# Value products of differential attention in fewer, longer groups, with the row-maximum scores spread anew

## The edit

The value product of a block of keys now does both banks of queries in one go, and blocks 4 and 5, and 6 and 7, stand together; the side scores stand before, between and behind the two scores of a block. Two late blocks share a slot of `probs`. The sums are turned into `ps_o` rather than `ps_x`, after the first score of the next pair. Normalised tokens are stored to DRAM in the first stage and loaded back for the scatter, which GpSimd starts earlier in the pair; the first stage writes the turned tokens straight into `xT`, without a copy by DMA.

```diff
-SIDE = {0: (0, 1, 0, 0), 1: (1, 1, 2, 1), 2: (1, 1, 1, 1), 3: (1, 1, 1, 1), 4: (1, 1, 2, 2), 5: (1, 1, 0, 1),
-        6: (1, 0, 0, 0)}
-WIDE_FROM = sum(sum(SIDE.get(c, ())) for c in range(QB // 2))
-WIDE_TO = WIDE_FROM + 8
-BANK = [(m - WIDE_FROM) % 4 if WIDE_FROM <= m < WIDE_TO else m % 2 for m in range(NPART)]
+SIDE = {0: (0, 2, 1), 1: (1, 1, 1), 2: (2, 0, 2), 3: (2, 0, 2), 4: (2, 0, 2), 5: (2, 0, 2), 6: (2, 0, 0)}
+WIDE_FROM = sum(sum(SIDE[c]) for c in range(QB // 2)) + SIDE[QB // 2][0] + SIDE[QB // 2][1]
+WIDE_TO = NPART
+BANK = [(m - WIDE_FROM + 2) % 4 if WIDE_FROM <= m < WIDE_TO else m % 2 for m in range(NPART)]
+VALUES = {1: (0,), 2: (1,), 3: (2,), 4: (3,), 6: (4, 5), 7: (6, 7)}
...
+            sp.wait_ge(xn_done, g + 1)
             if loads:
-                sp.wait_ge(xn_done, g + 1)
-                sp.dma_start(x_in[:, p], x_tiles[bass.ds(g + 2, 1)].rearrange("g p t d -> (g p) t d")
-                             ).then_inc(x_loaded[p], 16)
-            sp.wait_ge(lo_done, g + 1)
-            sp.dma_start(xT[:, :, :, bass.ds(g * GRP, GRP)].bitcast(F32), turned[:, p].bitcast(F32)
-                         ).then_inc(kept[p], 16)
+                sp.dma_start(x_in[:, p], x_tiles[g + 2]).then_inc(x_loaded[p], 16)
+            sp.dma_start(xn_tiles[g], xn[:, p]).then_inc(xn_saved[p], 16)
...
+        def probs_at(c, h):
+            if c < QB // 2:
+                return (2 * c + h) % NP, c * P, S
+            return (c // 2 - 2) * 2 + h, c * P - GRP * (c % 2), S - GRP * (c % 2)
+        def probs_free(n, c):
+            return QB * n + {0: -2, 1: 0, 2: 1, 3: 2, 4: 3, 5: 3, 6: 4, 7: 4}[c]
...
         def step(n, p, adds=True, splits=True, stages=True, clears=()):
+            take_rows(n, p)
             for c in range(QB):
                 for h in range(2):
                     cut_diagonal(n, c, h)
-                if c == 3:
-                    finish_token(n, p)
-                if c >= QB - TOP_K:
-                    scatter_token(n, p, c - (QB - TOP_K))
+                if c < 2:
+                    scatter_token(n, p, c)
...
+            for k in range(2, TOP_K):
+                scatter_token(n, p, k)
...
             if m == 0:
                 pe.wait_ge(stacked, 192 * (n + 1))
-                if isinstance(n, int) and n == 1:
-                    pe.wait_ge(max_turned, 1)
-                elif not isinstance(n, int) or n > 1:
-                    pe.wait_ge(ob_done, n - 1)
+            if m == 1:
+                wait(pe, max_turned, n)
...
-        def value(n, p, c, bank):
-            q0, q1 = max(c * P, bank * GRP), (bank + 1) * GRP
...
+        def value(n, p, c):
+            if c == 0:
+                pe.wait_ge(v_staged, n + 1)
+                wait(pe, ob_done, n)
+            pe.wait_ge(cut, NSTEP * n + 2 * c + 2)
+            for bank in range(c * P // GRP, 2):
+                q0, q1 = max(c * P, bank * GRP), (bank + 1) * GRP
+                for h in range(2):
+                    at, first, _ = probs_at(c, h)
+                    first += q0 - c * P
+                    last = nc.tensor.matmul(ps_o[h * 64:(h + 1) * 64, q0:q1], v_ones[:, p, c, :],
+                                            probs[:, at, first:first + q1 - q0], start=(c == 0),
+                                            stop=(c * P + P >= q1))
+            last.then_inc(pv_done, 1)
...
         def turn_out(n):
             pe.wait_ge(o_copied, n + 1)
-            if isinstance(n, int) and n == NPAIR - 1:
-                pe.wait_ge(ob_done, n)
-            else:
-                pe.wait_ge(max_turned, n + 2)
             for i in range(QB):
-                last = nc.tensor.transpose(ps_x[:, i * P:(i + 1) * P], o_raw[:, i * P:(i + 1) * P], ident[:])
+                last = nc.tensor.transpose(ps_o[:, i * P:(i + 1) * P], o_raw[:, i * P:(i + 1) * P], ident[:])
...
             for c in range(QB):
-                after = SIDE.get(c, (0, 0, 0, 0))
-                for h in range(2):
-                    score(n, p, c, h)
-                    some(after[h])
+                before, between, behind = SIDE.get(c, (0, 0, 0))
+                some(before)
+                score(n, p, c, 0)
+                if c == 0 and turns:
+                    turn_out(n - 1)
+                some(between)
+                score(n, p, c, 1)
+                some(behind)
                 if c == PROJECT_AT and projects:
                     project(n + 3, 0, range(0, DC // 2))
-                if c > 0:
-                    for bank in range(2):
-                        value(n, p, c - 1, bank)
-                        some(after[2 + bank])
-            if sides:
-                turn_max(n + 1, (p + 1) % NB)
-            if projects:
-                project(n + 3, 0, range(DC // 2, DC))
-            value(n, p, QB - 1, 1)
+                if c == QB - 1:
+                    if sides:
+                        turn_max(n + 1, (p + 1) % NB)
+                    if projects:
+                        project(n + 3, 0, range(DC // 2, DC))
+                for v in VALUES.get(c, ()):
+                    value(n, p, v)
             if projects:
                 project(n + 3, 1)
-            turn_out(n)
```

More of the change, by code:

```diff
@@ L72, in build @@
     slot_out = nc.dram_tensor("slot_results", (NROW, D), F32, kind="Internal").ap()
+    xn_dram = nc.dram_tensor("tokens_normed", (T, D), F32, kind="Internal").ap()
     with ExitStack() as whole:
@@ L100, in build @@
         x_tiles = x.rearrange("b (g t p) d -> (b g) p t d", p=P, t=GT)
-        x_rows = x.rearrange("b (t p) d -> (b t) p d", p=P)
+        xn_rows = xn_dram.rearrange("(t p) d -> t p d", p=P)
         out_tiles = out.rearrange("b (g t p) d -> (b g) p t d", p=P, t=GT)
@@ L115, in build @@
                     project_tokens(nc, ctx, x_tiles, (lq1, lk1, lq2, lk2), wvT, wr, xT, v_all, scores_r, ident,
-                                   lam_sum, rms_eps, wqk, pair_weights, mean_std)
+                                   lam_sum, rms_eps, wqk, pair_weights, mean_std,
+                                   xn_dram.rearrange("(g t p) d -> g p t d", p=P, t=GT))
                 with ExitStack() as ctx:
@@ L121, in build @@
                           (woT, we1, we3, we2, ws1, ws3, ws2), w_raw, wo_raw, raw_loaded, wo_loaded, xg, xg_loaded,
-                          o_free, x_rows, mean_std, rows, slots, scattered,
+                          o_free, xn_rows, rows, slots, scattered,
                           blank, padded)
@@ L130, in project_tokens @@
 def project_tokens(nc, ctx, x_tiles, lams, wvT, wr, xT, v_all, scores_r, ident, lam_sum, rms_eps, wqk,
-                   pair_weights, mean_std):
+                   pair_weights, mean_std, xn_tiles):
     sb = lambda n, s, d=F32: ctx.enter_context(nc.sbuf_tensor(n, s, d))
@@ L140, in project_tokens @@
     std = sb("std", [P, NT])
-    turned = sb("turned", [P, 2, 2, DC, GRP], F32R)
     wv_raw = sb("wv_raw", [P, DC, NV])
@@ L159, in project_tokens @@
         "xt_in_psum", "hi_done", "lo_done", "v_in_psum", "v_copied", "r_copied"))
-    kept = [sem(f"kept{i}") for i in range(2)]
+    xn_saved = [sem(f"xn_saved{i}") for i in range(2)]
     lam_a, lam_b = sem("lam_a"), sem("lam_b")
@@ L194, in _ @@
         for p in range(2):
-            sp.wait_ge(kept[p], 16 * (NG // 2))
+            sp.wait_ge(xn_saved[p], 16 * (NG // 2))
     @block.gpsimd
@@ L220, in normalise @@
             dve.wait_ge(rstd_done, g + 1)
-            if not (isinstance(g, int) and g < 2):
+            if g >= 2:
                 dve.wait_ge(xt_in_psum, g - 1)
+                dve.wait_ge(xn_saved[p], 16 * (g // 2))
             for t in range(GT):
@@ L230, in low_part @@
             dve.wait_ge(hi_done, g + 1)
-            nc.vector.tensor_tensor(turned[:, p, 1], ps_t[p][:], turned[:, p, 0].bitcast(F32), ALU.subtract
+            nc.vector.tensor_tensor(xT[:, 1, :, g * GRP:(g + 1) * GRP], ps_t[p][:],
+                                    xT[:, 0, :, g * GRP:(g + 1) * GRP].bitcast(F32), ALU.subtract
                                     ).then_inc(lo_done, 1)
@@ L278, in high_part @@
             act.wait_ge(xt_in_psum, g + 1)
-            if not isinstance(g, int) or g >= 2:
-                act.wait_ge(kept[p], 16 * (g // 2))
-            nc.scalar.activation(turned[:, p, 0], ps_t[p][:], ACT.Copy).then_inc(hi_done, 1)
+            nc.scalar.activation(xT[:, 0, :, g * GRP:(g + 1) * GRP], ps_t[p][:], ACT.Copy).then_inc(hi_done, 1)
         def values_out(g):
@@ L327, in values @@
             for t in range(GT):
-                cols = slice(t * P, (t + 1) * P)
+                cols = slice(g * GRP + t * P, g * GRP + (t + 1) * P)
                 n = 0
@@ L332, in values @@
                         n += 1
-                        last = nc.tensor.matmul(ps_v[:, t, 0:NV], turned[:, p, a, c, cols], b[:, c, :],
+                        last = nc.tensor.matmul(ps_v[:, t, 0:NV], xT[:, a, c, cols], b[:, c, :],
                                                 start=(n == 1), stop=(n == 3 * DC))
```

(44 more changed lines are left out.)

## The computation

```python
xn = _layernorm(x)                       # x: (4, 1024, 256)
# attention: 8 heads, two score maps each (query/key width 32), causal
attn = softmax(scores + causal, axis=-1)
attn = attn[:, :nh] - attn[:, nh:] * lmbda
out = einsum('bhqk,bhkd->bhqd', attn, v) # then an RMS norm of groups of 4, and wo
# feed-forward: 16 experts, 4 of them per token, and a shared expert
x = x + attention(xn) + feed_forward(xn)
```

## The kernel as it stood

| what | us |
|---|---|
| median of 3 runs | 1416.11 (1414.44 to 1416.69) |
| profiled execution, its own time | 1413.97 |
| span of the profile | 1412.2 |
| TensorE (PE) busy | 1259.2 (89%) |
| VectorE (DVE) busy | 879.3 (62%) |
| ScalarE (ACT) busy | 611.8 (43%) |
| GpSimd (POOL) busy | 534.5 (38%) |

### Profiler output for the unedited kernel

One profiled execution on the slowest core, in us unless ns is written; L12 is line 12 of the kernel. 1 busy time (PEld: TensorE's weight loads), 2 busy tenths in 40 slices (PEclk: granted clock), 3 DMA queues, 4 the chain that ended last, 5 costly groups with the idle time before them and its releaser, 6 DMA issues. The chain is left out here.

```text
span 1412.2 us, 22716 instructions
## 1 busy us (share of the span) xinstructions
PE 1259.2 (89%) x6756; PEld 808.6 (57%) x6756; DVE 879.3 (62%) x2312; ACT 611.8 (43%) x1061; POOL 534.5 (38%) x993
## 2 busy tenths in 40 slices
PE   5527999999999999999999999893898999999985
PEld 4424454444544544544544544442887888888874
DVE  7675666666666666666666666535545444478875
ACT  3203444444343444444443443344556555445441
POOL 0010544544534444445445344552000000177775
PEclk9857999999999999999999999995999999999997
DMA  6616345344354353453443443565445455346673
GB/s 218 211 25 161 86 106 124 90 115 111 96 121 102 94 125 97 104 127 89 112 117 91 120 105 87 160 207 181 146 160 168 158 167 162 119 151 232 211 239 100
DMA packets 155782, 190.55 MB, mean 135 GB/s; under 512 B 50193, under 2 KB 111121, under 8 KB 154641
## 3 DMA queue, kind: packets, MB, share of 16 engines
q1 hardware_dynamic: 142608, 153.44, 39.5%
q0 software_dynamic: 13056, 35.67, 7.8%
HBM read 73.43 MB, written 56.62 MB: 92 GB/s over the span
## 5 line engine op out<-in xcount | busy, mean ns | idle before, releaser
L936 ACT ACTIVATE probs<-ps_s 128x512 f32<-128x512 f32 (+7 forms) x512 | 308.6, 648 | 404.3 <-PE ps_s L839 366.7
L856 PE MATMUL ps_o<-probs,v_ones 128*64 128x512 f32 (+3 forms) x1536 | 333.4, 513 | 6.0 <-POOL probs L718 5.8
L985 DVE CUSTOM_DVE_ANT_0 masked_part<-ps_x,mask 128x384 bf16<-128x384 f32 (+2 forms) x442 | 219.2, 498 | 150.4 <-PE ps_x L815 141.7
L718 POOL TENSOR_SCALAR_AFFINE_SELECT probs<-probs 128x128 f32<-128x128 f32 x512 | 147.8, 293 | 405.4 <-ACT probs L936 400.5
L815 PE MATMUL ps_x<-stack 96*128 96x512 f32 (+1 forms) x632 | 239.3, 398 | 17.9 <-DVE o_b L1016 13.0
L1203 POOL DMA_INDIRECT picked<-slot_results,rows x128 | 133.1, 1040 | 306.7 <-DMA slot_results<-ys 263.6
L815 PEld LDWEIGHTS ps_x<-stack 96*128 96x128 f32 x632 | 115.0, 190 | 233.6 <-DVE part_max L985 139.1
L839 PE MATMUL ps_s<-stack 97*128 97x512 f32 (+3 forms) x768 | 236.8, 372 | 5.2 <-issue 2.2
L839 PEld LDWEIGHTS ps_s<-stack 97*128 97x128 f32 x768 | 132.2, 193 | 57.6 <-issue 20.6
L988 DVE TENSOR_REDUCE part_max<-ps_x 128x1 f32<-128x512 f32 x190 | 131.1, 690 | 51.0 <-PE ps_x L815 51.0
L747 POOL DMA_INDIRECT slot_tokens<-token,token_rows x128 | 129.5, 1011 | 49.1 <-issue 48.7
(11 more groups left out here) (192 smaller groups left out, 2135.2 us busy)
## 6 DMA issues: line engine op xcount, KB each, us to landing
stack<-qk_hi SPq DMA_DIRECT2D x256, 128.0 KB
xs<-slot_tokens SPq DMA_DIRECT2D x72, 256.0 KB, 2.8
slot_results<-ys SPq DMA_DIRECT2D x72, 256.0 KB, 2.0
stack<-qk_lo SPq DMA_DIRECT2D x128, 128.0 KB
xT<-turned SPq DMA_DIRECT2D x8, 1024.0 KB, 5.4
tokens_turned<-xT SPq DMA_DIRECT2D x32, 256.0 KB, 2.7
xg<-tokens_turned SPq DMA_DIRECT2D x8, 1024.0 KB
x_in<-in_L_attn_x SPq DMA_DIRECT2D x8, 512.0 KB, 5.3
```

Of the source, the lines that this page charges most:

```text
L718: pool.affine_select(out=probs[:, at, c * P:(c + 1) * P], in_=probs[:, at, c * P:(c + 1) * P], compare_op=ALU.is_ge, fill=0.0, base=0, pat ...
L856: last = nc.tensor.matmul(ps_o[h * 64:(h + 1) * 64, q0:q1], v_ones[:, p, c, :], probs[:, (2 * c + h) % NP, q0:q1], start=(c == 0), stop=(c ...
L936: nc.scalar.activation(probs[:, s % NP, c * P:S], ps_s[h][:, c * P:S], ACT.Exp, scale=SCALE).then_inc(exped, 1)
L985: nc.vector.tensor_tensor_reduce(masked_part[:, m % 4, 0:width], part, mask[:, GRP - width:GRP], 1.0, -3e38, ALU.add, ALU.max, out).then_i ...
```

## Measured

The kernel now needs 1.4% more time.

| | before | after |
|---|---|---|
| median, us | 1416.40 (4 runs) | 1435.74 (4 runs, 1432.14 to 1438.55) |
| ratio, 95% interval | | 1.0137 (1.0113 to 1.0161) |
| profiled execution, us | 1413.97 | 1433.21 |
| span of its profile, us | 1412.2 | 1431.4 |
| PE busy in the span | 1259.2 (89%) | 1246.6 (87%) |

The kernel became 1.4% slower. The whole loss lies in attention: 18.7 of the 19.2 us between the two spans. The rest cancels: attention starts 2.6 us earlier and what follows it takes 3.0 us longer. (Attention reaches past the last of these copies, further than the 920 us given for it above.)

A forecast was written before the change was run, and what follows sets the result against it. Attention was taken to be bound by TensorE's instruction stream. Savings of 69 and 13 us, less 13, 15 and 10 us of new waits, gave about 44 us net: 1372 us predicted, range 1345 to 1402.

The forecast's parts named there:

- Six borders between value groups: Attention on TensorE: six of twelve groups go, each costing some 0.36 us beside its columns; 2.2 us a pair, 69 us saved.
- The wait for the combined sums: First row-maximum score's wait for `o_b`, 13.0 us in all, goes because the turned sums leave `ps_x`.
- A new wait at the start of a pair: Third row-maximum score waits for the first maximum, after VectorE combines the sums: about 13 us, plus up to 15 us more.
- Waits for maxima in bunches of two: Attention: VectorE's maxima, 11 us a pair, come in bunches of two between longer value groups; 10 us of waits.
- The first stage: Before attention: loses a copy of the turned tokens and gains a store; counted as even.
- the other side: Border losses hide waits for maxima, returning as stalls of 0.8 us per pair start, 0.4 in four blocks; 1425 us, slower 0.09.

## Looking back

### Why the prediction was wrong

It forecast 1372 us, faster by 44; measured was 1435.74, slower by 19, so the two lie 63 us apart. The main cause of the slowdown is TensorE's clock: in 13 of the first 28 intervals between pairs it stood at half level for some 3 us, and those pairs took 27.5 us where the others took 25.9, about 21 us in all. With the wait ahead of the third row-maximum product filled with repeated products, and nothing else changed, every pair but the last ones ran at full clock and the kernel took 1413.96 us, 22 us less. That cause was in no term of the sum. That the gain is missing is a second matter: the waits for row maxima, priced at 10 us, came to some 43 (1.33 us a pair), and the wait at the start of a pair, priced at 28, to some 41 (1.27 us a pair). By this estimate over 32 pairs the two terms were short by 33 and 13 us; with the 21 of the clock that is near the 63. Each step:

- **Six borders between value groups (value products that stand together on TensorE) and other products, 0.36 us each, 2.2 us a pair: right in sum, in part by luck.** With maxima over 128 columns only (narrow maxima below), in both kernels, a pair takes 25.68 us before and 24.33 after, 1.35 less, although the kernel after then waits 0.37 + 0.89 us at the start of a pair and the one before 0.44. So the borders gave 1.35 + 1.26 - 0.44 = 2.17 us, if the waits for maxima that narrow reductions leave are alike in both. The Trainium skill, "TensorEngine Tiling (Array Packing)", under "Key Properties", says that a change of tiling mode, not of the tile alone, drains TensorE. The trace agrees as far as 0.36 us were gained for each group of 64-column products dropped; it does not show what TensorE does in that time. The split of the 0.36 was wrong: the prediction read 0.2 us on the way into a group, from a product at 503.96 us and a group at 504.39, but with narrow maxima the group follows the same product after 0.33 us and not 0.43, so half of the 0.2 was a wait for a maximum. In the trace after, a group follows a 512-column product after 0.33 us where another product does after 0.23 or 0.24, its first bank takes 0.47 us where the next takes 0.43, the product behind it follows 0.52 us after its last bank's start, and the one behind that after 0.34. That is about 0.1 us in, 0.05 within and 0.2 out, some 0.34 in all.
- **The wait for the combined sums, 13.0 us, removed: right.** It was 0.45 us a pair and is gone from the trace after.
- **A new wait at the start of a pair, priced at 28 us in all, 0.9 us a pair: the wait was found, its size too small.** It is 0.39 us ahead of the first score, which the sum did not have, and 0.88 us ahead of the third row-maximum product, 1.27 us. The new place of the eight transposes that turn the sums caused most of it: before the change they filled the time in which TensorE waits for VectorE to take the low part of a projection (what rounding left of it) out of the first score's bank; behind the first score they leave that gap empty, and VectorE gets the sums later, stands idle for 0.65 us and reaches the first maximum late. With the transposes alone put back to the end of the pair, a pair took 25.1 us, 0.83 less, at full clock in all but the last ones, and the kernel 1389.7 us, 1.8% faster than before the change.
- **Waits for maxima in bunches of two, priced at 10 us in all, 0.3 us a pair: the term that was most mis-sized.** With narrow maxima the pair after falls from 25.93 to 24.33 us and the pair before from 25.95 to 25.68: the waits are 1.60 us against 0.27, 1.33 us more a pair, some 43 us over 32 pairs. The prediction judged by VectorE's 11 us a pair of work in 26; but two products into two banks must wait, in their place, for the reductions of the two before them, and while the longer value group runs VectorE soon has nothing to reduce: in the trace after it stood idle for 1.84 us around the first group of a pair and then, one block on, TensorE waited for it. Its average load said nothing about that.
- **Together, per pair at full clock:** -2.17 (borders) - 0.45 (the old wait) + 1.27 (start) + 1.33 (maxima) = -0.02 us; measured 25.95 before and 25.93 after. The sum closes because the 2.17 us were got from the same pair times, so it is an account and no second proof. The gain was real, and all of it came back, as waits for maxima and as the gap ahead of the first score.
- **The first stage, counted as even: nearly so.** Attention starts 2.6 us earlier.
- **The clock: missing.** A chance of 0.09 stood for the other side, with 1425 us by stalls of 0.8 us at each pair's start and 0.4 in each of four blocks. The stalls came in about that size (0.88 us at the start; 0.28, 0.32, 0.59 and 0.42 in four blocks), but beside real border gains, which they only cancelled. What made the kernel slower was that TensorE, with these waits, no longer kept its clock. The Trainium skill, "TensorE: Matmul & The Clock Gate", under "A second HAM failure mode: psum-queue depth-cycling", tells of a kernel in which short idle times between groups, as banks are cycled, let the clock swing between its two levels. The trace agrees, with 0.50 and 1.00 as its levels within a pair and 1.6 us lost each time.

What stays open: what decides that the clock falls in 13 intervals and not in 15, though all have nearly the same waits. In all 13 it fell 6.6 to 7.5 us after the copy of the sums, 1.6 to 2.4 us behind the end of the 0.88 us wait. Four falls in a row stand at 184.2, 211.5, 238.8 and 266.1 us, 27.3 us apart in pairs of 27.55, so each came some 0.25 us earlier in its pair, and the pair behind the fourth kept its clock. So where in its course a pair stands at such a moment matters, as far as these rows go. The wait of 0.88 us alone is not enough: with narrow maxima the waits at the start of a pair are the same (0.37 and 0.89 us), but those in the blocks behind are shorter, and no pair fell among the first 28. The idle time that the profile shows differs little, 1.26 us a pair there and 1.53 in the changed kernel. That both kinds of wait add up to the fall is argued from these runs, not shown by one of its own.

### What to carry to other kernels

Fewer borders between value groups and other products were worth what they cost (2.17 us a pair), but the products that stood between the groups need a place where their banks are free by then: look at the distance from each product to the reduction that frees its bank, not at the reducing engine's load. Keep work that fills a known wait (here eight transposes) where it is. And when a change brings TensorE new waits, read the granted clock pair by pair: here 13 pairs whose longest wait was under a microsecond lost 1.6 us more by the clock.

### What was not expected of the hardware

Adding work made the kernel faster: eight needless products of 256 columns in each pair brought it from 1435.74 to 1413.96 us, and in the profiled execution TensorE then kept its full clock but for the last pairs. The half clock came not in the idle time but some 2 us after it, under full load (0.69, 0.50, 0.50 and 0.60 in four successive microseconds at a busy share of 1.00), and a single idle time of 0.88 us in a pair of 26 us was the largest that stood ahead of it.
